# Gelu, down product and inverse query lengths moved between attention phases of a four-layer kernel

### What is the reference?

```python
# layer 0: h += attention(ln1(h), ln1(h)); h += attention(ln2(h), context); gated feed-forward
# layer 1: one-head attention of text on projected audio, output product, layer norm
# layer 2: self-attention, cross-attention (16 heads of 8), then
h = _layernorm(x, ln3_g, ln3_b)
h = gelu(h @ mlp_w1.T + mlp_b1, approximate=False) @ mlp_w2.T + mlp_b2
x = x + h
# layer 3: cross-attention whose rotated queries and keys are made unit length per head
xn = x * rsqrt(mean(x * x) + EPS_RMS) * norm_w
q = _rotate((xn @ wq).reshape(B, T_dec, 16, 8), cos, sin)
q = q / maximum(norm(q, axis=-1), EPS_L2)
out = softmax(q @ k.T * sqrt(8)) @ v
return residual + out @ wout
```

### What does the change do?

`PARTS` takes block 0's `hidden` (Gelu) into `cross2` at step 33 of 39, and `down`, `squares` and `rms_t` at steps 36 to 38; the steps before them are issued closer together, from step 26 to 32. Block 1's layer-norm turn, up product and Gelu go from ahead of `l3a` into it. Block 0's inverse lengths, by Sqrt on ScalarE and a reciprocal on VectorE before, come from GpSimd's power, as block 1's did. The tables are no longer loaded ahead by `table_for`. In the first attention the turn of the audio rows moves behind the phase, the banks of `ctx` and of the values change, and one scaling of outputs is issued later. The idle products change in number, and new ones (`products_ahead`) stand at the start of the shifted attentions.

```diff
@@ -207,8 +207,8 @@
 PARTS = [
     ("", [("start", 0, None, "ctx", 0, 1000)]),
     ("self0", [("start", 0, "ctx", "v1", 0, 1), ("start", 0, "v1", None, 2, 5), ("audio", 0, None, "ahat", 4, 5),
-               ("audio", 0, "ahat", None, 5, 9)]),
-    ("", in_order("mid0.wo values2.w0 values2.w2 mid0.stats values2.w4 values2.w6 mid0.hat mid0.ln2 values2.k0")),
+               ("audio", 0, "ahat", "audio_t", 7, 8)]),
+    ("", in_order("mid0.wo audio.audio_t values2.w0 values2.w2 mid0.stats values2.w4 values2.w6 mid0.hat mid0.ln2 values2.k0")),
     ("cross0", []),
     ("", in_order(
         "mid1.wo mid1.stats mid1.wt keys2.kv0 mid1.hat keys2.kv1 keys2.kl0 mid1.ln3 mid1.wf keys2.kl1 mid1.g mid1.x1_t "
@@ -220,13 +220,14 @@
     ("", in_order(
         "mid2.m2_t mid2/1.t keys3.kt0 keys3.kt1 mid2.q mid2/1.nat_t mid2.high mid2/1.wo mid2.low mid2/1.stats mid2.qt "
         "keys3.kt2 keys3.kt3 mid2/1.hat")),
-    ("cross2", [("mid2", 1, "m2_t", None, 0, 11), ("mid3", 0, None, "hidden", 26, 39)]),
-    ("", [("mid3", 0, "hidden", "squares", 0, 100), ("mid3", 1, None, "nat_t", 50, 60),
-          ("mid3", 0, "squares", "q", 150, 250), ("mid3", 1, "nat_t", "hat", 260, 350), ("mid3", 0, "q", "unit", 360, 500),
-          ("mid3", 1, "hat", "hidden", 510, 600), ("mid3", 0, "unit", "low", 610, 650), ("mid3", 1, "hidden", "down", 660, 670),
-          ("mid3", 0, "low", None, 700, 1000)]),
-    ("l3a", [("mid3", 1, "down", "high", 0, 8)]),
-    ("", [("mid3", 1, "high", None, 0, 1000)]),
+    ("cross2", [("mid2", 1, "m2_t", None, 0, 11), ("mid3", 0, None, "hidden", 26, 33),
+                ("mid3", 0, "hidden", "down", 33, 34), ("mid3", 0, "down", "q", 36, 39)]),
+    ("", in_order(
+        "mid3/1.t mid3.q mid3/1.nat_t mid3.qrope mid3/1.wo mid3.root mid3/1.stats mid3.unit mid3.high mid3.low mid3/1.hat "
+        "mid3.qt")),
+    ("l3a", [("mid3", 1, "m3_t", "hidden", 0, 1), ("mid3", 1, "hidden", "squares", 1, 2), ("mid3", 1, "squares", "q", 2, 3),
+             ("mid3", 1, "q", "root", 3, 4), ("mid3", 1, "root", "low", 5, 6), ("mid3", 1, "low", "qt", 6, 7)]),
+    ("", [("mid3", 1, "qt", None, 0, 1000)]),
     ("l3b", [("end", 0, None, None, 2, 8)]),
     ("", [("end", 1, None, None, 0, 1000)]),
 ]
@@ -261,7 +262,9 @@
 
     chain, s, content = key
     if chain == "self0" and content[0] == "v":
-        return "third" if content == "v0" else "chain"
+        return "third" if content == "v0" else "fourth"
+    if chain == "start" and content == "ctx":
+        return "fourth"
     if chain == "cross0" and content[0] == "w":
         return "aside" if content == "w1" else "fourth"
     if chain in ("self0", "cross0", "audio") or chain == "start" and content != "ln1":
@@ -334,10 +337,9 @@
 
 
 IDLE_PRODUCTS = {
-    ("mid1", 0, "ln3"): 4, ("mid1", 0, "text"): 1, ("mid1", 0, "m1_t"): 22, ("mid1", 0, "qkv0"): 2, ("mid1", 0, "qt0"): 5,
+    ("mid1", 0, "ln3"): 4, ("mid1", 0, "text"): 1, ("mid1", 0, "m1_t"): 28, ("mid1", 0, "qkv0"): 2, ("mid1", 0, "qt0"): 5,
     ("mid2", 0, "m2_t"): 1, ("mid2", 0, "q"): 1, ("mid2", 0, "qt"): 5,
-    ("mid3", 0, "down"): 6, ("mid3", 0, "rms_t"): 2, ("mid3", 0, "q"): 1, ("mid3", 0, "qt"): 2,
-    ("mid3", 1, "m3_t"): 9, ("mid3", 1, "qt"): 5,
+    ("mid3", 0, "qt"): 4, ("mid3", 1, "m3_t"): 1, ("mid3", 1, "qt"): 5,
     ("self0", "start"): 0, ("cross0", "start"): 0, ("self2", "start"): 6, ("cross2", "start"): 6, ("l3a", "start"): 6, ("l3b", "start"): 4,
 }
 
@@ -618,6 +620,11 @@
 
                 for _ in range(IDLE_PRODUCTS.get(key, 0)):
                     nc.tensor.matmul(SC[2][:, 0:P], part["wq2"][:, 0:P], part["wq2"][:, P:2 * P], start=True, stop=True)
+
+            def products_ahead(n):
+
+                for _ in range(n):
+                    nc.tensor.matmul(PT[1][:, 0:P], part["wq2"][:, 0:P], part["wq2"][:, P:2 * P], start=True, stop=True)
 
             def products_of_zeros(n):
 
@@ -1014,7 +1021,6 @@
                                                 xz[:, of_block(s)], start=True, stop=True)
                     fills(last, key)
                     yield "down"
-                    idle_products((name, s, "down"))
                     key = name, s, "down"
                     fill_bank(key)
                     for j in range(4):
@@ -1128,9 +1134,7 @@
                     key = projection_key(ph, pair, of)
                     pe.wait_ge(sem[bank_read(key)], FILL[key])
                 if step == 1 and ph.name == "self0":
-                    for content in ("v0", "v2"):
-                        key = "self0", 0, content
-                        pe.wait_ge(sem[bank_read(key)], FILL[key])
+                    pe.wait_ge(sem[bank_read(("self0", 0, "v0"))], FILL["self0", 0, "v0"])
                 if step >= 2:
 
                     pe.wait_ge(sem["attention_exp"], ph.at("exp", 2 * step - 2))
@@ -1165,8 +1169,8 @@
 
                 if ph.at("out_scaled", g) > 0 and not last_group(ph, g):
                     pe.wait_ge(sem["attention_out_scaled"], ph.at("out_scaled", g))
-                if ph.name == "cross0" and g == 0:
-                    key = "cross0", 0, "w7"
+                if g == 0:
+                    key = ("start", 0, "ctx") if ph.name == "self0" else ("cross0", 0, "w7")
                     pe.wait_ge(sem[bank_read(key)], FILL[key])
                 if ph.name == "self0" and g == 4:
                     key = "start", 0, "v3"
@@ -1201,9 +1205,13 @@
                             scores_for_max(ph, step)
                         for quad in range(ph.quads):
                             if step == ph.turn_step(quad):
+                                if quad == 0:
+                                    products_ahead(ph.per_quad // 2)
                                 turn_shifted(ph, quad)
                         if 0 < step < ph.lead:
-                            nc.tensor.matmul(PT[1][:, 0:P], part["wq2"][:, 0:P], part["wq2"][:, P:2 * P], start=True, stop=True)
+                            products_ahead(1)
+                        if step == ph.lead and ph.per_quad == 4:
+                            products_ahead(4)
                         if v >= 0:
                             shifted_scores(ph, v)
                         if v > 2 and v % 2 == 1:
@@ -1467,31 +1475,19 @@
                     if s == 1:
                         block_affine((name, s, "m3_t"), "m3g", "m3b")
                     yield "hidden"
-                    if s == 0:
-                        table_for(ACT.Gelu)
                     key = name, s, "up"
                     act.wait_ge(sem[filled(key)], FILL[key])
                     for j in range(4):
                         last = nc.scalar.activation(mlp_hidden[:, j, of_block(s)], bank_of(key)[:, j * P:(j + 1) * P], ACT.Gelu,
                                                     bias=cols_of["bmlp1"][:, j:j + 1])
                     last.then_inc(sem[bank_read(key)], 1)
-                    if s == 0:
-                        table_for(ACT.Sqrt)
                     yield "rms_t"
                     turned_block((name, s, "rms_t"), xz[:, of_block(s)], scale=cols_of["normw"][:, 0:1])
-                    if s == 0:
-                        yield "root"
-
-                        act.wait_ge(sem["squares0"], 1)
-                        nc.scalar.activation(q_norm[:, 0, :], q_squares[:, 0, :], ACT.Sqrt).then_inc(sem["root0"], 1)
-                        table_for(ACT.Gelu)
                     yield "high"
 
                     act.wait_ge(sem[tag("mid3_queries", s)], 1)
                     queries_high(name, s)
                     yield from masked_block(name, s)
-                    if s == 0:
-                        table_for(ACT.Exp)
 
                 elif name == "end":
 
@@ -1779,6 +1775,7 @@
                     yield "stats"
                     statistics(xs, QB)
                     yield "hat"
+                    dve.wait_ge(sem[filled(("audio", 0, "audio_t"))], FILL["audio", 0, "audio_t"])
                     normalised((name, s, "ln2"), xs)
                     add_row(s, "bo2")
                 elif name == "mid1":
@@ -1970,8 +1967,6 @@
                     yield "unit"
 
                     dve.wait_ge(sem[tag("root", s)], 1)
-                    if s == 0:
-                        then(nc.vector.reciprocal(q_norm[:, s, :], q_norm[:, s, :]))
                     unit_length(y4, 1, q_norm[:, s:s + 1, :]).then_inc(sem[tag("mid3_queries", s)], 1)
                     yield "low"
                     queries_low(name, s)
@@ -2086,9 +2081,11 @@
                         project(ph, content)
                     if step == ph.steps - 1:
                         inverse_sums(ph, ph.groups - 1)
-                    if g is not None:
+                    elif g is not None:
                         scale_out(ph, g)
                     yield
+                if ph.name == "self0":
+                    scale_out(ph, ph.groups - 2)
                 scale_out(ph, ph.groups - 1)
 
             enter()
@@ -2237,10 +2234,9 @@
```

(7 more changed lines are left out.)

### Where does the old version spend its time?

One profiled execution on the slowest core, in us unless ns is written; L12 is line 12 of the kernel. 1 busy time (PEld: TensorE's weight loads), 2 busy tenths in 40 slices (PEclk: granted clock), 3 DMA queues, 4 the chain that ended last, 5 costly groups with the idle time before them and its releaser, 6 DMA issues.

```text
span 284.8 us, 5563 instructions; the slowest of 8 cores (280.1 to 284.8 us)
## 1 busy us (share of the span) xinstructions
PE 257.8 (91%) x2034; PEld 175.7 (62%) x2034; DVE 160.3 (56%) x409; ACT 172.2 (60%) x416; POOL 57.7 (20%) x86
## 2 busy tenths in 40 slices
PE   6989997999999999999989788988879998879894
PEld 5566574675545555468887776657645556665663
DVE  2246577335755655573663778856966882544312
ACT  2377656335666666663724067983397888488581
POOL 4378601011000000000100399931000001001200
PEclk9999999799999999999999999999988999999999
DMA  5998000000000000000000000000000000000000
GB/s 162 268 320 310 10 3 0 0 3 0 0 1 2 0 2 0 0 5 0 2 0 0 2 0 0 2 2 1 2 0 1 2 2 0 2 0 2 3 0 21
DMA packets 2636, 8.07 MB, mean 28 GB/s; under 512 B 273, under 2 KB 1138, under 8 KB 2354
## 3 DMA queue, kind: packets, MB, share of 16 engines
q1 hardware_dynamic: 2610, 7.72, 8.9%
HBM read 7.59 MB, written 0.13 MB: 27 GB/s over the span
## 4 chain that ended last, share of the span: by engine, by line
PE 62%; ACT 17%; DVE 12%; issue 5%; POOL 1%; DMA 1%; ACTq 0%; POOLq 0%; DVEq 0%
PE turned L603 8%; PE scores L1141 8%; PE heads_out L1177 6%; ACT query_masks L1258 4%; ACT probs_t L1529 3%; PE scores L1056 3%; PE turned L1077 3%; ACT probs L1509 3%; PE scores L620 2%; PE heads_out L1091 2%; PE queries_m L726 2%; PE chain_bank L603 2%; DVE nmax L2002 2%; PE queries_m L603 2%; ACT probs_t L1538 2%
## 5 line engine op out<-in xcount | busy, mean ns | idle before, releaser
L2002 DVE TENSOR_REDUCE nmax<-scores 128x1 f32<-128x512 f32 (+1 forms) x84 | 55.9, 686 | 21.6 <-PE scores L1141 8.8
L1509 ACT ACTIVATE probs<-scores,nmax 128x256 f32<-128x256 f32 (+1 forms) x48 | 27.5, 579 | 6.9 <-DVE nmax L2002 6.9
L2118 POOL TENSOR_TENSOR rstd<-var_eps,minus_half 128x2 f32<-128x2 f32 (+1 forms) x7 | 5.3, 763 | 123.2 <-DVE var_eps L1626 123.2
L603 PEld LDWEIGHTS turned<-first,probs 128*128 128x128 f32 x192 | 20.5, 140 | 15.8 <-issue 10.0
L1529 ACT ACTIVATE probs_t<-turned 128x512 f32<-128x512 f32 x48 | 26.5, 596 | 3.5 <-PE turned L1077 2.5
L603 PE MATMUL turned<-first,probs 128*128 128x128 f32 x192 | 26.5, 280 | 1.5 <-ACT probs L1509 1.5
L1258 ACT ACTIVATE probs_t<-turned 128x512 f32<-128x512 f32 x24 | 14.3, 598 | 21.4 <-PE turned L603 21.2
L620 PE MATMUL scores<-wq 128*128 128x128 f32 x176 | 23.0, 277 | 0.0
L1177 PE MATMUL heads_out<-probs_t,values 128*64 128x256 f32 x168 | 22.1, 399 | 0.2 <-ACT probs_t L1258 0.2
L620 PEld LDWEIGHTS scores<-wq 128*128 128x128 f32 x176 | 21.1, 192 | 1.1 <-issue 0.7
L1258 ACT ACTIVATE query_masks<-scores 32x128 fp32r<-32x128 f32 x64 | 17.1, 267 | 7.2 <-PE scores L603 6.6
(11 more groups left out here) (330 smaller groups left out, 554.9 us busy)
## 6 DMA issues: line engine op xcount, KB each, us to landing
kept<-kept_dram SPq DMA_DIRECT2D x1, 1536.0 KB, 23.6
kept<-kept_dram SPq DMA_DIRECT2D x1, 1024.0 KB, 16.4
rows<-rows_dram SPq DMA_DIRECT2D x1, 960.0 KB, 12.2
keys<-late_dram SPq DMA_DIRECT2D x1, 528.0 KB, 10.5
values<-qk_dram SPq DMA_DIRECT2D x2, 256.0 KB, 4.7
values<-qk_dram SPq DMA_DIRECT2D x1, 512.0 KB, 7.5
wq<-wq_dram SPq DMA_DIRECT2D x1, 512.0 KB, 13.8
k<-k_dram SPq DMA_DIRECT2D x1, 384.0 KB, 14.7
```

Source lines behind the costliest of these rows:

```text
L603: return nc.tensor.transpose(out, in_, ident)
L1509: last = nc.scalar.activation(out, src, ACT.Exp, bias=nmax[:, h * QB + qb:h * QB + qb + 1], accum_out=sums[:, qb, h:h + 1])
L2002: nc.vector.tensor_reduce(nmax[:, at:at + width], src, AX.X, ALU.max, negate=True).then_inc(sem["attention_max"], 1)
```

### How fast was the old version?

| what | value |
|---|---|
| time, median of 3 runs | 287.73 us (287.34 to 288.49) |
| the profiled execution's own time | 286.61 us |
| its span, slowest core (core 4) | 284.8 us |
| spans of the cores, 0 to 7 | 282.7, 280.4, 280.1, 283.9, 284.8, 283.0, 280.3, 283.4 us |
| their mean granted TensorE clock | 0.985, 0.998, 0.998, 0.982, 0.986, 0.986, 0.998, 0.986 |
| busy TensorE, VectorE, ScalarE, GpSimd | 91%, 56%, 60%, 20% of the span |
| the chain that ended last, by engine | PE 62%, ACT 17%, DVE 12%, issue 5% |
| GpSimd's power over 128 x 64 (`k_norm`, L2208) | 10.576 us |

### Did it help?

The kernel now needs 4.4% more time.

The changed kernel takes 302.02 us (median of 4 runs, 301.08 to 302.07) where the kernel before took 288.11 us beside it: slower, ratio 1.0437 (95% interval 1.039 to 1.0485), which is 12.6 us of 288.1; the two medians themselves lie 13.9 us apart. In the profiles of two experiments (block 0's steps put back; both placements undone) some cores ran at a lower clock for much longer than the others, so rows and stretches of these two are taken from the others.

What follows compares the result with a forecast made beforehand. The prediction took a chain of dependent steps between two attentions as the bound, not any engine's total: 287.7 - 2.4 (block 0 earlier) + 2.4 (block 1's chain) - 1.7 (clock) = 286.0 us, range 283.2 to 289.2.

Steps and rivals of the forecast that it cites:

- a shorter gap: Between the third layer's cross-attention and block 0's last attention: 10.1 us in place of 15.6, 5.5 fewer.
- 1.7 us won from TensorE's clock: Added products and shorter waits in the first attention give back about half of two low-clock stretches' loss, 1.7 us each.
- block 1's chain: In block 0's last attention, behind its first Exps with two loads: first Exp to next scores some 15.5 us, from 13.1.
- The price inside the cross-attention: ScalarE takes two loads, the Gelu and a copy there, 4.1 us, about 1.0 filling its waits: 3.1 us more.
- the power at 2.9 us: In the gap, GpSimd's power for 16 columns, estimated from 0.54 us for one and 10.58 for 64.
- My strongest way to slower: Block 1's chain in block 0's last attention waits a further 3 us for Gelu, clock drops stay: about 290.5 us.

### Why was the prediction wrong?

I forecast 286.0 us; the kernel took 302.0. The changed kernel moves block 0's Gelu and down product into the third layer's cross-attention, and block 1's up product and Gelu into block 0's last attention. The forecast was: a shorter gap between the third layer's cross-attention and block 0's last attention, part of it paid inside the cross-attention, 2.4 us given back inside the last attention, and 1.7 us won from TensorE's clock.

**The main cause** is that the moved work did not fill idle time of the attentions but became part of their chains. In block 0's last attention it cost 8.3 us on a core (core 6) that was at full clock there: from its first Exp to the first Exp of block 1's attention the stretch grew from 13.8 to 22.1 us, and with block 1's moved steps alone put back it was 13.8 on every core again and the ratio to the kernel before fell from 1.0437 (1.039 to 1.0485) to 1.0203 (1.0044 to 1.0362). In the cross-attention block 0's moved steps cost 8.2 us (32.6 to 40.9 us on core 6), and 6.4 on a core where idle products in TensorE's waits kept its clock at 1.00, against 3.9 us that the gap between the two attentions lost (5.2 at that clock). With both placements undone and all else left as changed, the ratio was 1.0041 (1.0006 to 1.0075), so the two placements are some 11.4 of the 12.6 us.

The step that failed first is block 1's chain, which I had lengthen by 2.4 us: it lengthened by 8.3. The 2.4 us are about one load and the Gelu; the products, the Exp and the waits that now stand between them and the first Exps were put at nothing, without a reason. The chain of waits of the kernel before, core 6, from the first Exps to block 1's query product (L766), and to the first scores of the next attention:

```profile
251.49 1.94 ACT probs_t L1538 x2
...
256.00 0.46 PE queries_m L766 x2
...
264.52 0.71 PE scores L1120 x2
```

and of the changed kernel, core 6:

```profile
258.19 1.94 ACT probs_t L1534 x2
260.12 0.35 ACT xz L1339
...
260.52 1.16 PE queries_m L1020 x8
261.68 0.48 PE scores L1126 x2
...
262.19 1.02 ACT probs_t L1534
...
263.23 1.28 ACT L1481
...
264.52 1.15 ACT mlp_hidden L1481 x4
...
265.71 1.16 PE queries_m L1027 x8
...
269.14 0.47 PE queries_m L773 x2
...
270.99 2.92 POOL q_norm L2239
...
274.58 1.01 ACT probs_t L1534
...
275.64 0.62 PE heads_out L1097 x16
276.26 1.31 PE scores L622 x10
...
279.55 0.71 PE scores L1126 x2
```

To the query product it is 10.95 us (269.14 less 258.19) where it was 4.51 (256.00 less 251.49). The affine step, the up product, a pair of scores, another Exp, the load, the Gelu and the down product now follow one another behind the first two Exps, 6.6 us in sum: each waits for the one ahead of it, for its result or because it stands behind it in the order of its engine. Before, the up product and the Gelu were done ahead of the first Exp. Behind the query product it is 10.4 us where it was 8.5: ScalarE's split of block 1's queries was issued ahead of the eighth Exp, waits for GpSimd's power (2.92 us), and so holds that Exp, the last outputs and the idle products behind them; TensorE waited 2.03 us there. Before, the eighth Exp began at 259.54 us, in the middle of the power, and TensorE ran outputs beside it. The power before and TensorE's wait after, core 6, from the timelines:

```profile
257.85 2.90 POOL L2243 TENSOR_TENSOR q_norm<-q_squares,minus_half 128x16 f32<-128x16 f32 x1 [13.94 <-DVE q_squares L1958]
...
275.64 0.62 PE L1097 MATMUL heads_out<-probs_t,keys 128*9 128x128 f32 x16 [2.03 <-ACT probs_t L1534]
```

Of the loss only one load, 1.28 us, and the Gelu, 1.15, are what I had counted; with Identity in place of Gelu, and so no loads in these attentions, the stretch was still 22.1 to 23.5 us (at a lower clock in part of it).

The price inside the cross-attention, forecast at 3.1 us, was also too small, 6.4 at full clock. ScalarE's two loads and Gelu took 3.75 us, as priced, but I let 1.0 us of them fall into its waits, and the waits grew instead. ScalarE's last copies of masked queries in the cross-attention, core 6, before and after:

```profile
230.35 1.11 ACT L1258 ACTIVATE query_masks<-scores 32x128 fp32r<-32x128 f32 x4 [0.22 <-PE scores L603]
...
235.00 1.11 ACT L1266 ACTIVATE query_masks<-scores 32x128 fp32r<-32x128 f32 x4 [1.87 <-PE scores L605]
```

The layer norm ahead of the Gelu is issued closer together, so TensorE's up product waited for it, with the input of these copies behind that product: a wait of 1.87 us on ScalarE where it was 0.22. And the down product (1.09 us) stands in TensorE's order ahead of the scores for the last Exps. 3.75 and 1.65 and 1.09 make 6.5, close to the 6.4; no run took these three apart.

The gap was forecast at 10.1 us in place of 15.6, and the power at 2.9 us. The power took 2.91. The gap took 11.7 to 12.4, and 10.4 when idle products kept TensorE's clock up in it: right but for the clock. It took both moves: with only block 1's steps put back the gap was 15.5 to 15.7 us, with only block 0's put back 16.5.

The clock was forecast the wrong way. I expected 1.7 us back; it cost 2.4 to 3.2 us. With idle products in three of TensorE's waits the ratio fell from 1.0437 to 1.0355 (1.0313 to 1.0396), 2.4 us, and on a core at full clock the two attentions and the gap took 71.5 us where core 6 of the changed kernel took 74.7. While ScalarE loaded and computed the Gelu, TensorE was idle for 3.9 us, and on the slowest core the granted clock behind it was 0.57 and 0.58 in two stretches of 4 us. The down product behind that wait took 2.01 us, and 1.09 with the wait filled. The Trainium skill ("TensorE: Matmul & The Clock Gate", Part 1: The HAM clock gate) tells of two levels, half and full, for an idle and a busy array; the two durations of the down product agree with that. Of the 1.7 us expected from the first attention and the added products, part came: the low stretch at 50 to 56 us, 0.72 to 0.79 on five cores before, was at 1.00 on all, and from the first Exp of the first attention to that of the cross-attention it was 192.3 us on average where it was 193.2. The stretch from 212 to 218 us was still at 0.73 on the slowest core. With both placements undone and these parts and the power kept, the kernel was 1.2 us slower than before.

So the sum at full clock is +6.4 in the cross-attention, -5.2 in the gap and +8.3 in the last attention, 9.5 us; with 3.2 us of clock it is the 12.7 of core 6. The ratio says 12.6. That the two agree is in part chance: core 6 lost little to the clock, and as a mean of the cores these stretches grew by 14.2 us. My strongest way to slower had the right mechanism, a chain of block 1 that waits for the Gelu and low clocks that stay, but 290.5 us as its price.

What stays open: the two parts of the loss in the last attention (6.4 us ahead of the query product, 1.9 behind it) are read from the chains and were not taken apart by a run; the split issued behind the eighth Exp was not tried. Cores differ by 1 to 2 us through the clock at the start of the cross-attention, in both kernels, and no run here says why.

### What carries over to other kernels?

Here work moved from a gap into an attention was not free, as its inputs and its readers lay on the attention's own chain. Before such a move, write down the moved steps as a chain from the first instruction that they wait for to the next phase's first input, and compare that with the phase's length, before adding up engine time. On engines that run in order, ask of each moved step what is issued behind it and how long it will wait at the head; that wait comes on top of its duration. And a wait for one engine can cost another its clock: TensorE idle behind a Gelu that took 3.75 us with its loads ran its down product in 2.01 us in place of 1.09, and filling this wait and two others gave 2.4 us back.

### What did the hardware show?

- A table load took 1.28 us and the Gelu began 0.02 us behind it; from the end of an Exp to the Gelu it was 1.31 us. The Trainium skill ("ScalarE: Activation LUTs", What ACT_TABLE_LOAD costs) gives about 1.28 us for the load, which agrees, and a drain of about 1.38 us besides, which does not show in these rows; the measurement decides, a switch cost 1.31 us here. The page's rule to do all of one set before switching (Rules for kernel authors) fits the outcome here: without the two switches inside it the cross-attention was 4.7 us shorter, clock included.
- GpSimd's power over 128 x 16 took 2.91 us, between 0.54 for one column and 10.58 for 64.
- An idle product of 128 x 128 in fp32 shows as two matmul records, 0.11 us each at full clock: 34 of them are 68 records and took 7.59 us.
